# Query, key and value projection inputs laid out part by part in DRAM

**Profiler page.** One profiled execution on the slowest core, in us unless ns is written; L12 is line 12 of the kernel. 1 busy time (PEld: TensorE's weight loads), 2 busy tenths in 40 slices (PEclk: granted clock), 3 DMA queues, 4 the chain that ended last, 5 costly groups with the idle time before them and its releaser, 6 DMA issues.

```text
span 125.2 us, 2243 instructions; the slowest of 8 cores (123.1 to 125.2 us)
## 1 busy us (share of the span) xinstructions
PE 117.6 (94%) x752; PEld 100.1 (80%) x752; DVE 104.2 (83%) x237; ACT 68.0 (54%) x199; POOL 61.8 (49%) x67
## 2 busy tenths in 40 slices
PE   6976899997999999999999999999999999999990
PEld 6972356885688888887988999999999999988870
DVE  1799169899989766999999779999999999999032
ACT  4010069999677889997954656444444244442000
POOL 3303780589999319992484351333333946531000
PEclk9999999999999999999999999999999999999999
DMA  3979996469989600798940000545454500000004
GB/s 72 120 112 390 378 215 171 147 130 308 299 279 356 258 5 0 254 292 275 349 181 3 0 0 5 161 165 171 169 160 169 161 22 0 0 0 5 0 0 168
DMA packets 5915, 18.63 MB, mean 149 GB/s; under 512 B 688, under 2 KB 1328, under 8 KB 5520
## 3 DMA queue, kind: packets, MB, share of 16 engines
q1 hardware_dynamic: 5136, 16.69, 43.3%
q0 software_dynamic: 480, 1.57, 4.8%
q10 hardware_dynamic: 288, 0.22, 0.7%
HBM read 17.96 MB, written 0.52 MB: 148 GB/s over the span
## 4 chain that ended last, share of the span: by engine, by line
PE 69%; DMA 8%; DVE 7%; POOL 5%; issue 4%; ACT 2%; SPq 1%; DVEq 0%; POOLq 0%
PE bank L1002 47%; DMA wq_raw<-wq 8%; PE bank L1147 4%; PE bank L1029 4%; PE bank L1129 3%; PE bank L1019 3%; PE bank L1117 3%; POOL rstd L365 2%; DVE sm L906 2%; PE bank L1213 2%; POOL km L372 1%; POOL rope_S L399 1%; DVE xgTL L746 1%; PE bank L1070 1%; DVE pt L913 1%
## 5 line engine op out<-in xcount | busy, mean ns | idle before, releaser
L441 POOL TENSOR_TENSOR low<-full,high 128x512 fp32r<-128x512 f32 x16 | 21.0, 1314 | 30.0 <-ACT high L583 30.0
L583 ACT ACTIVATE high<-full 128x512 fp32r<-128x512 f32 x32 | 19.7, 632 | 22.4 <-DVE full L935 22.4
L940 DVE TENSOR_TENSOR low<-full,high 128x512 fp32r<-128x512 f32 x16 | 23.9, 1494 | 0.0
L1002 PE MATMUL bank<-x1H,high 128*128 128x256 f32 x64 | 18.4, 287 | 0.0
L1002 PE MATMUL bank<-x1H,low 128*128 128x256 f32 x64 | 18.0, 281 | 0.0
L1002 PE MATMUL bank<-x1L,high 128*128 128x256 f32 x64 | 17.9, 280 | 0.0
L935 DVE SCALAR_TENSOR_TENSOR full<-int,s_up 128x512 f32<-128x512 int32 x16 | 16.5, 1028 | 0.0
L1002 PEld LDWEIGHTS bank<-x1H,high 128*128 128x128 f32 x64 | 12.1, 188 | 1.0 <-POOL low L441 0.5
L1002 PE MATMUL bank<-high,x2H 128*128 128x512 f32 x32 | 12.6, 395 | 0.0
L1002 PE MATMUL bank<-high,x2L 128*128 128x512 f32 x32 | 12.6, 394 | 0.0
L935 DVE SCALAR_TENSOR_TENSOR full<-int,s_dn 128x512 f32<-128x512 int32 x16 | 12.6, 787 | 0.0
(11 more groups left out here) (175 smaller groups left out, 281.3 us busy)
## 6 DMA issues: line engine op xcount, KB each, us to landing
int<-w_steps SPq DMA_DIRECT2D x16, 512.0 KB, 8.8
wkv_raw<-wkv SPq DMA_DIRECT2D x2, 512.0 KB, 10.4
upB_raw<-up_b SPq DMA_DIRECT2D x1, 1024.0 KB, 8.6
s_up<-s_up_in SPq DMA_DIRECT2D x1, 1024.0 KB, 12.0
wo_raw<-wo SPq DMA_DIRECT2D x1, 1024.0 KB, 6.4
xT_raw<-xT SPq DMA_DIRECT2D x2, 256.0 KB, 7.4
wq_raw<-wq SPq DMA_DIRECT2D x2, 256.0 KB, 9.5
wq_raw<-wq SPq DMA_DIRECT2D x1, 512.0 KB, 11.1
```

The source lines that it names most:

```text
L441: nc.gpsimd.tensor_tensor(low_w, full_w, high_w.bitcast(F32), ALU.subtract).then_inc(low_up, 1)
L583: nc.scalar.activation(half_of(slots[j % SLOTS][HIGH], half), half_of(slots[j % SLOTS][FULL], half), ACT.Copy).then_inc(high, 1)
L940: nc.vector.tensor_tensor(low_w, full_w, high_w.bitcast(F32), ALU.subtract).then_inc(low_dn, 1)
L1002: mm = nc.tensor.matmul(dst, w, m, start=(first and i == 0), stop=(last and i == len(pairs) - 1))
```

**Old kernel.**

| what | value |
|---|---|
| time, median of 3 | 126.41 us (125.93 to 127.99) |
| profiled execution, slowest core | span 125.2 us |
| spans of the 8 cores | 123.1 to 125.2 us |
| PE busy | 117.6 us (94%) |
| DVE busy | 104.2 us (83%) |
| DMA share of the chain that ended last | 8%, all of it the load of wq |
| packets | 5915, 18.63 MB |
| xT loads | 2 x 256 KB, median 7.4 us to landing |
| wq loads of one slice | 2 x 256 KB, median 9.5 us to landing |
| wq load of two slices | 512 KB, 11.1 us to landing |
| wkv loads | 2 x 512 KB, median 10.4 us to landing |

**Computes.**

```
# x: (8, 256, 512) float32; H, G, HD = 8, 4, 64
q = x @ Wq.T                       # 8 heads of 64
k = x @ Wk.T ; v = x @ Wv.T        # 4 groups of 64
q, k = rope(rms(q)), rope(rms(k))
# k and v are written into paged pools at the slots that block_tables name,
# then attention over a window of 256 keys, softmax, @ v, @ Wo.T
y = ffn_4bit(attention_out)        # up, relu, down, each with a LoRA term
return x + y
```

**Modification.** Before, xT, wq and wkv are stored as 128 rows, one for a partition, each with its four slices k side by side: 4 KB, 8 KB and 8 KB a row. A load of one or two slices takes 2 KB or 4 KB out of each row. After, each load's part is a block of its own in DRAM, in which the 128 pieces lie one behind the other. The destinations in SBUF, the sizes, the order and the waits are the same.

```diff
+WQ_PARTS = [slice(0, 1), slice(1, 2), slice(2, KD)]
...
             sp.dma_start(iin[:], ints).then_inc(ints_in, 16)
-            for i, ks in enumerate((slice(0, 1), slice(1, 2), slice(2, KD))):
+            for i, ks in enumerate(WQ_PARTS):
                 if i < 2:
-                    sp.dma_start(xT_raw[:, 2 * i:2 * i + 2, :], xT[:, 2 * i:2 * i + 2, :]).then_inc(x_in[i], 16)
-                sp.dma_start(wq_raw[:, ks, :], wq[:, ks, :]).then_inc(wq_in[i], 16)
+                    sp.dma_start(xT_raw[:, 2 * i:2 * i + 2, :], xT[i]).then_inc(x_in[i], 16)
+                sp.dma_start(wq_raw[:, ks, :], wq[P * ks.start:P * ks.stop, :].rearrange("(p k) d -> p k d", p=P)).then_inc(wq_in[i], 16)
             for i in range(2):
-                sp.dma_start(wkv_raw[:, 2 * i:2 * i + 2, :], wkv[:, 2 * i:2 * i + 2, :]).then_inc(wkv_in[i], 16)
+                sp.dma_start(wkv_raw[:, 2 * i:2 * i + 2, :], wkv[i]).then_inc(wkv_in[i], 16)
...
+    def parts(a, n, cuts):
+
+        t = tiles(a, n)
+        return np.concatenate([np.ascontiguousarray(t[:, ks]).reshape(-1, a.shape[-1]) for ks in cuts], 0)
+
+    halves = [slice(0, KD // 2), slice(KD // 2, KD)]
+
...
-        "wq": tiles(by_pair(Wq).T, KD),
-        "wkv": tiles(np.concatenate([Wk, Wv], 0).T, KD),
+        "wq": parts(by_pair(Wq).T, KD, WQ_PARTS),
+        "wkv": parts(np.concatenate([Wk, Wv], 0).T, KD, halves).reshape(2, P, KD // 2, ROW),
...
-        per_core.append({"ints": ints, "own_pages": everywhere(table[b]), "xT": tiles(x[b].T, KD), "x_own": x[b], **same})
+        per_core.append({"ints": ints, "own_pages": everywhere(table[b]), "xT": parts(x[b].T, KD, halves).reshape(2, P, KD // 2, T), "x_own": x[b], **same})
```

**After the run.** New time over old: 0.9952, so close to no change.

The kernel after takes 125.91 us (median of 20, 124.85 to 126.6), the kernel before 126.44 us beside it (median of 20, 125.93 to 128.39). The ratio is 0.9952, with a 95% interval of 0.9928 to 0.9975: faster by 0.5%. Of the 20 executions before, six took 127.5 us or more; of those after, none.

A forecast was written before the change was run, and what follows sets the result against it. The prediction took the first 20 us to be bound by the query weights' load, then the token gather, with at most 1.4 us to win; 126.41 - 0.4 = 126.0 us, range 125.1 to 126.8 us.

The forecast's parts named there:

- The chain stands on the query weights' load: In the first 20 us: the second one-tile part, asked for at 2.58 us, ends the wait after 10.29 us.
- No byte and no packet is removed: All loads: partition rows stay 2 KB or 4 KB, the same number of packets expected; only their addresses become adjacent.
- Stride alone costs little at full rate: Queues after 9.4 us: 335 to 410 GB/s, though key and value weights there are strided too.
- scattered first reads: Possible cause of the slow stretch, about 4.4 to 8.8 us at 67 to 161 GB/s; if so, it could shrink.
- A quarter of the slow stretch saved, query weights 1.1 us earlier: Early loads: 4.4 us at about 115 GB/s, a quarter of it saved, brings the query weights 1.1 us earlier.
- At most 1.4 us can be won before the gather of the tokens stops it: Token transposes start at 17.8 us; their gather arrives at 14.2 to 16.4 us, so at most 1.4 us is won.
- Of this 0.4 us arrives: At the kernel's end: 0.4 us counted as the likely part, since later stages wait on other gathers; 126.0 us.
- The way to the other side: 16 queues reading one narrow block hinder each other; query weights come 1 us later, passed down the chain: 127.4 us.

**Why the prediction was right, and where a step failed.**

The forecast was 126.0 us, within 125.1 to 126.8 us; measured were 125.91 us, 0.5% less than before. The main cause of the gain: the old layout has all loads of the query weights draw from the same rows, 8 KB apart, of which each takes 2 or 4 KB, and this starved four of the eight cores at 87 to 106 GB/s from 4.4 to 8.8 us, so that their query matmuls started at 10.4 to 10.5 us. With the contiguous blocks all cores move 230 to 273 GB/s there and start at 8.45 to 9.46 us. The kernel before with nothing changed but 2 KB of unused space behind every 8 KB row (1 KB behind the 4 KB rows of the tokens) moved 220 to 241 GB/s on all cores and took 0.9891 (0.9848 to 0.9935) of the time of the kernel before. With the query weights alone laid out part by part no core was starved either, and the mean span of a core (its time from first to last instruction, over all cores and executions) fell by 0.80 us, though the time of the slowest core could not be told from before (ratio 0.9957, 0.988 to 1.0035); with the tokens alone four cores stayed at 68 to 82 GB/s and the mean span fell by 0.06 us; with the key and value weights alone four cores stayed at 91 to 105 GB/s. No run separates what the tokens and the key and value weights add once the query weights are cured.

Point by point:

- *The chain stands on the query weights' load.* Right for the profiled core: it held 10.29 us of the chain before, and after no load of theirs is in it. But the step took one core for all. Four cores had no wait for that load before, and their start moved by -0.5 to +0.7 us.
- *No byte and no packet is removed.* Right: 5915 packets and 18.63 MB in both.
- *Stride alone costs little at full rate.* Right: with rows 10 KB apart the pieces are as strided as before and all cores move 220 to 241 GB/s in the first loads. What the prediction put down to "scattered first reads" is something narrower. In the layout where the loads share their rows they starve at 8 KB and not at 10 KB. The distance alone is not enough for it: with a block of its own for each load, and rows still 8 KB apart, seven of eight cores were not starved (149 to 273 GB/s), or none (187 to 312 GB/s) when each part kept its old place in the row. The fast stretch before, at 335 to 410 GB/s on the profiled core, carried pieces of both halves of the rows. A kernel in which every part had a block of its own but all lay in the first half of their 8 KB rows moved 166 to 215 GB/s from 8.8 to 14.3 us on seven cores; with the parts back in their old halves, 226 to 305, on top of more moved before on most cores. The Trainium skill, "DMA: Bandwidth & Descriptors", in "Latency and other measured facts", tells of copies whose rows stand a large power of two apart: 207 GB/s at 512 KiB, 164 at 2 MiB, 103 at 4 MiB, and 214 again when the rows of 4 MiB are padded by 4 KiB; it infers, unverified, that the streams of the partitions then meet in the same memory channels. The runs here agree that padding restores the rate, at a far smaller distance, 8 KB; that channels are the reason no run here shows.
- *A quarter of the slow stretch saved, query weights 1.1 us earlier.* Too small, and this is the term that was mis-sized. On core 7 the rate in that stretch went from 106 to 231 GB/s, over half of it saved, and the loads of one slice land 2.8 us earlier (6.7 for 9.5 us); on the other late cores 1.2 to 2.5 us earlier. TensorE can't use all of it, since its filler matmuls end at about 9 us: the late cores start their query matmuls 1.0 us (core 0) to 1.75 us (core 4) earlier. That this lies near 1.1 us is luck.
- *At most 1.4 us can be won before the gather of the tokens stops it.* The mechanism is right and the size near: the slowest core of before transposes its first tokens at 16.14 us, not 17.83 us, 1.69 us earlier, and it waits 0.50 us for that gather, which lands inside the 14.2 to 16.4 us forecast for it. Its span fell from 125.2 to 124.0 us.
- *Of this 0.4 us arrives.* Measured 0.53 us (126.44 - 125.91). The 0.4 us was chosen and not worked out, so the match in size is partly luck, and the reason given was only half of it. The time is that of the slowest of eight cores. Core 1 had started at 8.69 us before and starts at 8.94 us after; ScalarE idles 1.77 us before and 1.76 us after ahead of splitting its second tile of tokens, and its span goes from 124.1 to 124.4 us. It now is the slowest core, so the end moved from 125.2 to 124.4 us in the traces although core 7 gained more. Core 1 is the slowest in 10 of the 20 executions after and in 7 of 12 with padded rows. So something other than the starved load sets the end of a core that was not late; what it is was not traced. Nor does the start explain every core: core 3, not late before, starts 0.5 us earlier and ends 2.0 us earlier.
- *The way to the other side: queues that read one narrow block get in each other's way, the query weights 1 us later, 127.4 us.* This did not happen: on no core do the query weights' loads of one slice land later than before (5.4 to 7.9 us after, 5.7 to 9.5 us before, median of each core).
- *Passed over: what a long wait does to TensorE's clock.* In the kernel in which only the tokens were laid out part by part, one core waited 2.42 us for them; the granted clock was 0.66 of full speed in the 3 us after 10 us, and its fourteen matmuls took 7.94 us where they took 6.25 us on a core that had waited 1.85 us. That core ended at 126.5 us. Two more cores in other kernels, held up for 2.07 and 1.88 us by the same load, took 7.94 us as well and ended at 126.7 and 126.2 us. The three have mean clocks of 0.986 and 0.987. The long executions of the old layout fit this: six of 20 took 127.5 us or more, none of 20 after, and none of 12 with padded rows. Beside the other runs the kernel before was executed 35 times without a core near 0.83 of full speed: each of the 17 executions of 127.8 us or more had a core with a mean clock of 0.986 or 0.987, and none of the 18 shorter ones had. That the early wait caused each of those was not traced, and with the query weights alone cured one execution of this kind (127.98 us) still came. A mean clock of this size doesn't prove a wait either: after, cores 5 and 6 have 0.988 and 0.987 from the stretch at 0.81 of full speed and end at 123.6 and 123.1 us.

Open: what picks the starved core. In the three traced kernels whose query weights have the old layout it is exactly one of each pair of neighbouring cores, but not always the same ones (0, 2, 4, 7; 1, 2, 4, 7; 1, 3, 5, 7), and with own blocks and parts in their old places one core of each pair is ahead too (298 to 312 against 187 to 206 GB/s). So something that two neighbours share may be involved; no run tests it. Open too is why loads with blocks of their own and rows 8 KB apart did not starve. The distance of the rows is shown as a cause for loads that share their rows; what collides in the memory is not.

**What to carry to other kernels.**

When a load takes a 2 KB piece out of each 8 KB row and its queues are busy but slow, look at it on every core, and either lay the piece out contiguously or pad the row (here from 8 KB to 10 KB): each ended the starvation. It is worth doing for the first load that TensorE waits on, where a late landing can also cost the clock. With several cores, what is won is the difference to the next slowest core, not what the starved core gains.

**What the runs showed of the hardware that was not expected.**

- A queue share says little of the rate: 0.96 of the time busy at 174 GB/s, and 0.97 busy at 377 GB/s (core 0 before, 8.8 to 14.3 us), with pieces of 2 and 4 KB in both.
- The rate of strided loads depended on the row distance (87 to 106 GB/s on four cores at 8 KB, 220 or more on all at 10 KB, where the loads share their rows), on whether each load had a block of its own (149 GB/s or more on seven cores at 8 KB), and on the place of the parts in the row.
- Where it starved, it starved one core of each neighbouring pair, in three traces of three (before; the tokens alone changed; the key and value weights alone changed).
- SyncE's own issues took longer on the starved cores. Those of two query-weight loads took 2.30 and 3.00 us on cores 0 and 7, and 0.90 or 0.91 us on every core after; on the starved cores 2 and 4 it was the next two issues, of the key and value weights, that took 3.53 and 3.64 us, against 0.98 to 1.90 us after.
- A wait of TensorE of 1.85 us left the matmuls behind it at full speed, one of 2.42 us in the same execution was followed by 7.94 us for the same fourteen. In other executions waits of 1.88, 2.07 and 2.48 us were followed by a granted clock of 0.50 of full speed (1.2 GHz), and two of 2.02 us were not.
- All four cores 4 to 7 were granted 0.81 of full speed together, for some 6 us, with TensorE busy.
